# Attention over 16 heads: two multiplies per head move from GpSimd to VectorE

## The edit

VectorE does the two multiplies for the next head at the start of each head's first half (`multiply(h + 1)`, ahead of the two flips). GpSimd's `head` keeps the two subtractions and the divisions; it waits for the new semaphore `multiplied` in place of `half_done`, and DVE waits for `parts_ready` and `half_done` ahead of its multiplies. Head 0's values are still prepared by GpSimd in the front stage.

```diff
-        LINKS = 4
+        LINKS = 2
+        multiplied = c.sem("multiplied")
...
             def head(h, u):
-                pool.wait_ge(half_done, START + 2 * h)
+                pool.wait_ge(multiplied, 2 * (h + 1))
                 pool.sem_inc(passed_p, 1)
-                prepare(ch, seq, ea, eb, vals, h + 1, 1 - u)
+                for part in range(2):
+                    ch.link(pool.tensor_tensor(vals[:, 1 - u, :, :, part + 1, :], vals[:, 1 - u, :, :, part, :],
+                                               high[:, 1 - u, :, :, part, :], ALU.subtract))
                 pool.sem_inc(parts_ready, 1)
                 divide(h)
...
+            def multiply(h):
+                dve.wait_ge(parts_ready, max(h - 1, 1))
+                if h >= 2:
+                    dve.wait_ge(half_done, START + 2 * (h - 1))
+                for w, e in ((0, ea), (1, eb)):
+                    dve.tensor_tensor(vals[:, h % 2, :, w, 0, :], seq[:, :, h, :], e[:, :, h:h + 1].to_broadcast([P, NT, C1]),
+                                      ALU.mult).then_inc(multiplied, 1)
...
                     if half == 0:
+                        if h + 1 < H:
+                            multiply(h + 1)
                         for q in SPLIT[1]:
                             flip(h, 1, q)
```

## The program it belongs to

```python
seq = (x @ W_seq).reshape(N, H, DH)                      # N 2048, H 16, DH 32
score1 = jnp.einsum('nhd,d->hn', seq, a1)
score2 = jnp.einsum('nhd,d->hn', seq, a2)
scores = jax.nn.leaky_relu(score1[:, :, None] + score2[:, None, :], negative_slope=0.2)
scores = scores + (1.0 - adj)[None, :, :] * -65500.0
attn = jax.nn.softmax(scores, axis=-1)
hidden = jnp.einsum('hij,jhd->ihd', attn, seq).reshape(N, D_IN)
hidden = jax.nn.elu(hidden @ W_out + b_out)
```

## The kernel as it stood

| what | value |
|---|---|
| median of 3 runs | 2095.55 us (2094.6 to 2096.21) |
| the profiled execution, its own time | 2092.81 us |
| its span, first to last instruction | 2091.1 us |
| PE / DVE / ACT / POOL busy | 92% / 63% / 54% / 25% of the span |
| attention, from the first matmul of head 0 to the end of the last head | about 129 to 598 us of the span |

### Its profile

The page is one execution under the profiler, slowest core; times in us unless marked ns, Lnnn a source line. Parts: engine busy times, 40 slices in busy tenths (PEclk is TensorE's granted clock), DMA queues, the critical chain, the costliest instruction groups (busy, mean ns, idle before and its releaser), DMA issues.

```text
span 2091.1 us, 39320 instructions
## 1 busy us (share of the span) xinstructions
PE 1924.5 (92%) x16095; PEld 1707.6 (82%) x16095; DVE 1312.6 (63%) x1959; ACT 1138.2 (54%) x1234; POOL 520.9 (25%) x336
## 2 busy tenths in 40 slices
PE   4969999999989499999959999699999999999998
PEld 4859999999977399999937888578888888888886
DVE  6789999999937667777668334733433424334342
ACT  4699988888856455555433222252544525344351
POOL 2033455544402312222202302450110202011011
PEclk9989999999989699999979999899999999999999
DMA  6456556664134578888677213333434535343442
GB/s 250 157 206 192 175 185 196 203 207 50 28 130 101 170 245 251 251 260 253 159 276 240 98 63 145 131 107 101 131 105 121 138 103 135 96 140 96 130 112 95
DMA packets 166829, 325.86 MB, mean 156 GB/s; under 512 B 16123, under 2 KB 53115, under 8 KB 162544
## 3 DMA queue, kind: packets, MB, share of 16 engines
q1 hardware_dynamic: 148368, 288.09, 42.2%
q0 software_dynamic: 18336, 35.98, 8.6%
HBM read 227.23 MB, written 105.50 MB: 159 GB/s over the span
## 4 chain that ended last, share of the span: by engine, by line
PE 43%; DVE 4%; issue 1%; DMA 1%; ACT 1%; SPq 0%; POOLq 0%; POOL 0%; DVEq 0%
PE moe_y_ps L2127 16%; PE moe_h_ps L177 6%; PE moe_h_ps L179 6%; PE moe_h_ps L178 6%; PE diff_acc L1744 2%; PE diff_acc L1745 2%; PE diff_acc L1732 2%; PE diff_acc L1733 2%; PE moe_xT_ps L2096 1%; PE diff_acc L1764 1%; PE moe_y_ps L2115 1%; DVE diff_s L1608 0%; DVE diffuse_z_lo L1857 0%; DVE diff_z_bn L1835 0%; DVE one_x L1832 0%
## 5 line engine op out<-in xcount | busy, mean ns | idle before, releaser
L2201 DVE TENSOR_TENSOR diffuse_z_lo<-moe_raw,diffuse_z_hi 128x2048 fp32r<-128x2048 f32 x64 | 146.6, 2293 | 227.9 <-ACT diffuse_z_hi L2158 227.9
L838 PE MATMUL attn_acc<-heads_vals,attn_below 128*128 128x99 bf16 x2560 | 249.0, 210 | 0.2 <-issue 0.2
L838 PEld LDWEIGHTS attn_acc<-heads_vals,attn_below 128*128 128x128 fp8e4 x2560 | 242.1, 96 | 0.4 <-issue 0.4
L836 PE MATMUL attn_acc<-heads_vals,one_x 128*128 128x99 bf16 (+1 forms) x2048 | 228.2, 224 | 15.1 <-DVE one_x L742 8.8
L836 PE MATMUL attn_acc<-heads_vals,heads_mask 128*128 128x99 bf16 (+1 forms) x2048 | 227.9, 224 | 6.7 <-issue 3.9
L2158 ACT CAST diffuse_z_hi<-moe_raw 128x2048 fp32r<-128x2048 f32 x64 | 122.0, 1908 | 192.5 <-PE moe_y_ps L2127 192.5
L838 PE MATMUL attn_acc<-heads_vals,gat_adj 128*128 128x99 bf16 x1536 | 212.9, 208 | 0.0
L684 ACT ACTIVATE heads_mask<-gat_s_row,heads_big_s 128x2048 fp8e4<-128x2048 f32 x104 | 197.7, 1988 | 23.6 <-PE attn_acc L838 23.6
L836 PEld LDWEIGHTS attn_acc<-heads_vals,one_x 128*128 128x128 fp8e4 x2048 | 195.7, 98 | 17.2 <-issue 16.9
L836 PEld LDWEIGHTS attn_acc<-heads_vals,heads_mask 128*128 128x128 fp8e4 x2048 | 195.8, 98 | 8.1 <-issue 8.0
L684 ACT ACTIVATE one_x<-gat_s_row,heads_big_s 128x2048 fp8e4<-128x2048 f32 x101 | 192.1, 1988 | 17.6 <-PE attn_acc L838 17.6
(11 more groups left out here) (392 smaller groups left out, 4902.6 us busy)
## 6 DMA issues: line engine op xcount, KB each, us to landing
moe_raw<-in_L_ffn_W_dram SPq DMA_DIRECT2D x64, 1024.0 KB, 5.1
sent<-all_zeros SPq DMA_DIRECT2D x12, 3084.0 KB
gat_s_row<-s_rows SPq DMA_DIRECT2D x16, 1024.0 KB, 6.4
diff_a<-in_adj_dram SPq DMA_DIRECT2D x32, 512.0 KB, 5.0
one_seq<-sent SPq DMA_DIRECT2D x23, 514.0 KB, 3.9
gat_s_row<-in_adj_dram SPq DMA_DIRECT2D x10, 1024.0 KB, 4.8
ahead_wg<-in_L_ffn_w_gate_dram SPq DMA_DIRECT2D x12, 768.0 KB, 6.9
ahead_wu<-in_L_ffn_w_up_dram SPq DMA_DIRECT2D x12, 768.0 KB, 9.1
```

The lines of the kernel that those rows point to most:

```text
L836: mm = pe.matmul(o[:, 0:first], mask[u][:, j, cols], both[:, 0:first], start=(j == 0 and b % 2 == 0), stop=(j == NT - 1), skip_group_check ...
L838: mm = pe.matmul(o[:, 3 * C1:6 * C1], second, both[:, 3 * C1:6 * C1], start=False, stop=(j == NT - 1), skip_group_check=True)
L2201: dve.tensor_tensor(w_lo[n % 2], raw[n % R][:], w_hi[n % 2][:], ALU.subtract).then_inc(w_low, 1)
```

## Expected

DVE was taken to bound attention, with PE close behind. Head 0's -0.6 us plus 12 heads at 1.1 gave +12.6 us, moving the profiled 2092.81 us to 2105.4; 2.7 us more for the median made 2108 us, range 2102 to 2113.

## Measured

Run time went up by 0.60%.

| | median | runs | profiled execution | its span |
|---|---|---|---|---|
| before | 2095.07 us | 4 (2093.7 to 2096.21) | 2092.81 us | 2091.1 us |
| changed | 2107.15 us | 4 (2105.66 to 2108.47) | 2105.66 us | 2103.8 us |

The changed kernel takes 1.0060 times as long, with a 95% interval of 1.0048 to 1.0072: 12.1 us more in the medians, 12.85 us in the two profiled executions. The prediction had 2108 us and +12.6.

The account below looks back on a forecast made before the run.

Parts of the forecast that it names:

- DVE leads, PE follows by the first flip: Steady heads: DVE sets the pace; PE waits at mask group 1, its pause growing from 0.15 to 1.2 us.
- Turns, instruction by instruction: DVE beside POOL: while one holds the shared ports the other stands fully blocked; a reduce reading PSUM is free of it.
- Two multiplies at 1.25 us: Added on DVE per head: two multiplies of 528 elements, 1.25 us together, bounds 0.86 and 2.3.
- The net of +1.1 us per head: DVE's steady head: +1.25 multiplies, +3.70 new losses to POOL, -3.82 old ones; head of 29.4 us.
- Head 0 at -0.6 us: DVE's first head: losses to POOL of 5.3 us replaced by 4.75 us of splits and multiplies, so -0.6 us.
- PE tied up to head 13: Only DVE's losses up to head 13's first flip count: heads 0 to 12, -0.6 + 12 x 1.1 = +12.6 us.
- The gap recurs: PE's 4.1 us stand in head 13, plus 1.7 us lost at low clock, comes again with the `tags` write.
- All later stages move as a block: Everything after attention shifts by the same delay, its own duration unchanged.
- Sharing: Rival: DVE and POOL share bandwidth, so POOL's busy time counts; -0.25 us per head for DVE, 2093.5 us; chance 0.08.
- dearer multiplies: Rival: DVE's multiplies cost 0.4 to 1.0 us more per head, reading at a large stride; 2113 to 2120 us; chance 0.09.
- the gap that stays away: Rival: PE's gap in head 13 doesn't come back and DVE leads to the end; +9.3 us, 2105 us; chance 0.18.

Follow-up runs that it names:

- the repeats: One more profiled execution of each kernel, unaltered: 2106.07 us for the changed kernel, 2093.49 us for the kernel before.

## Looking back

### Why the prediction was right or wrong

- **DVE leads, PE follows by the first flip: held.** PE's pause went from 0.15 to 1.41 us and stayed at that place.
- **Turns, instruction by instruction: held**, in four ways (splits doubled, left out, shifted by two idle multiplies, put beside reduces).
- **Two multiplies at 1.25 us: held.** 265.60 to 267.24 us less the division's 0.43 is 1.21.
- **The net of +1.1 us per head: mis-sized, 1.36 measured.** The term is the splits' price. I took 1.64 us for each, from the AND of 270.60; the flips lose 1.78 and the AND 1.75, 0.25 us more together. In the kernel before, the split was already 0.9 us old when that AND was issued, waiting for the compare's end, and so probably had its turn some 0.1 us ahead of the AND's start (an AND behind a compare lost 1.64 us again with the splits doubled); the 1.81 us of the second split alone was the better row.
- **Head 0 at -0.6 us: held.** Its first reduce came 1.16 us earlier, of which 0.64 lies ahead of the first flip, in the front stage, and belongs to the execution; -0.5 is the change's, in the repeats too.
- **PE tied up to head 13: held in kind.** PE passes to group 1 of head 13 at 527.46 us, in the kernel before at 512.25, 15.2 us earlier. Without the front stage's 0.6 the change's own delay is 15.8 us, twelve heads at 1.36 less 0.5; the forecast was 12.6. The repeats say the same: 527.94 against 510.73, and 1.35 of these 17.2 us are the front stage's.
- **The gap recurs: held, but its size was one execution's.** 5.52 us with 6.8 us of low clock, against 3.89 with 3.4; in the repeats it is the other way round, 5.46 and 3.4 in the changed kernel against 6.89 and 6.8 in the kernel before. The step that read one execution's gap as the kernel's gap failed. Attention as a whole ended 17.7 us later, 15.6 in the repeats, not 12.6.
- **All later stages move as a block: missed.** They took 4.9 us less in the first profile (1488.0 against 1492.9), 3.1 in the repeats. The span came out at +12.7 because this nearly cancels what the head's price and the gap had added. That is luck: attention was forecast 5.1 us too short, what follows it 4.9 us too long.
- **The rivals.** Sharing (0.08) is refuted by the doubled splits and by the splits beside the reduces; dearer multiplies (0.09) by their rows; the gap that stays away (0.18) by all four profiles of the two kernels. Its price of +9.3 us for the changed kernel, though, was fair: with the tags write out of the way attention ended at 609.69 us, 11.6 us behind that of before's first profile; it had been priced with a head of 1.1 us more.

The rule of the Trainium skill's "GPSIMD Engine Reference" (section "Engine selection"), to give elementwise work to VectorE as the quicker engine, agrees with the rows on which engine is quicker (0.67 us on DVE, 1.10 us for the same multiply on POOL in the front stage, 1.6 times as long). Following it cost 12 us here. The exclusive lock of the Trainium skill's "SBUF — State Buffer" (section "SBUF: two separate sides"), with `tensor_reduce` outside it (section "Who interferes with whom"), is what priced it; the runs agree: doubled splits cost 3.34 us, splits beside reduces 0.24 us each.

### What to carry to other kernels

Where two engines take turns, as DVE and POOL do here, a transfer of work between them is priced by whom each instruction then meets, not by busy time: POOL gave up half of its work and the head got longer, since a split that had run beside a PSUM reduce came to stand ahead of an AND. Look for the instructions of the leading engine that don't need the turn, and let the other engine's long ones start there. And read a stall without a releaser in more than one execution before it becomes a term of a sum.

### What the runs showed that was not expected

A write of small packets (4159 under 512 B in 16 us) goes with a gap of PE in all nine profiles that have it late in attention, at a place in PE's program that has nothing to do with that write. The gap is 1.1 to 6.9 us long, or 7.0 in two pauses, and has the low clock behind it in eight of the nine. Issued 385 us earlier (at 123.5 instead of 509.1 us), the same write costs no gap in any of three profiles, and the kernel before gains 0.4% from that alone.
